# Head attention: the copy of the values out of PSUM changes from ScalarE to VectorE

## The chip, the cores and the metric

The program runs on the 8 cores of one Trainium2 chip, each on two of the 16 batch entries, with no exchange between cores. The metric is the device time in microseconds of the slowest core. Five engines work side by side on a core: TensorE (PE in the rows; its weight loads PEld), VectorE (DVE), ScalarE (ACT), GpSimd (POOL) and SyncE (SP). Each runs its own list of instructions in order and waits on semaphores for the others.

## The reference

A decoder layer in float32: self-attention with rotary positions, an attention with quantised projections, a mixture of experts, each followed by a residual and a layer norm. The change lies in the second:

```python
q = _ln(fp8_linear(ln_out, wq), qln_w, qln_b)      # 8 groups of 2 heads, 128 wide
k = _ln(fp8_linear(ln_out, wk), kln_w, kln_b)
v = fp8_linear(ln_out, wv)                         # no norm on the values
core = gqa(q, k, v)                                # softmax(q k / sqrt(d)) v
qx = _ln(fp8_linear(ln_out, wqx), qxln_w, qxln_b)
kx, vx = split(cond @ w_kv_x.T); kx = _ln(kx, kxln_w, kxln_b)
xout = gqa(qx, kx, vx)
catq = div_clamp_fp8(concat(core, xout), smooth)
x = _layernorm(x + catq @ wproj.T * scale)
```

## The kernel before, in words

The engines' lists are written out by hand: stage A (self-attention), stage L (norm and quantised inputs), stage B (head attention, this change), stage C (experts). Stage B works through 16 halves, h = 0 to 15. A half is two groups of one batch entry, in the self attention (h even) or the cross attention (h odd): 4 query heads, 2 key heads and 2 value heads. For one half, in this order:

- PE projects the queries (`project_q`, L1098, L1099) into `bank_q`, and the keys and values side by side (`project_kv`, for odd halves L1116 to L1118) into one PSUM bank `bank_kv[h % 2]`: keys in columns 0 to 255, values in 256 to 511.
- DVE takes the moments of the six heads (`moments`, or `query_stats` L977 and `key_moments` L983, L987).
- POOL makes the reciprocal roots (`roots`, L853 to L856, four instructions).
- ACT norms the queries (`norm_q`, L910) and the keys (`norm_k`, L917), and copies the values (`keep_v`, L922) from PSUM to `vv[h % 3]` in SBUF.
- PE turns queries and keys (`turn_q` L1126, `turn_k` L1134), ACT keeps them (`keep_qk`, L927, L930), PE makes the scores (`scores`, L1144).
- DVE takes the maxima (`maxima`, L999), ACT the exponentials with their sums (`exps`, L937), DVE the reciprocals of the sums (`sums`, L1004), POOL weighs the probabilities (`weights`, L863).
- PE turns them (`turn_p`, L1153), ACT keeps them (`keep_p`, L943), PE multiplies them with the values (`weigh`, L1160), DVE scales the product (`scaled`, L1009).
- For every two halves DVE rounds to fp8 (`rounding_begins` L644 to L646, `rounding_adds` L1021, `rounding_ends` L1024), PE applies the output projection (`out_product`, L1175), and DVE adds it (`add_out`, L1029).

The halves overlap. In step H each engine does a fixed list over several halves. DVE: `maxima(H)`, then on odd H from 5 `add_out`, then `scaled(H-1)`, on even H from 4 `rounding_adds`, then `sums(H)`, on odd H from 3 `rounding_begins`, then the moments of half H+3 (with `rounding_ends` between them on even H). ACT: `norm_q(H+1)`, `keep_p(H-1)`, `norm_k(H+1)`, `keep_v(H+1)`, `exps(H)`, `keep_qk(H+1)`, and on steps 1, 2, 5 and 6 a weight split (`split_high`, L903). PE: `scores(H)`, on odd H from 5 `out_product`, then `weigh(H-1)`, `turn_q(H+1)`, `turn_k(H+1)`, `project_q(H+3)`, `project_kv(H+3)`, `turn_p(H)`. POOL: `weights(H)`, a split of weights on some steps (L844), `roots(H+3)`.

Step 0 differs: ACT does `exps(0)` ahead of `norm_q(1)` and `norm_k(1)`; DVE does `maxima(0)`, eight instructions of stage L (`lows`, L770), `sums(0)`, `moments(2)`; POOL does `weights(0)` and then `roots(2)`. The steps 14 and 15 are written out behind the loop. `project_kv(h)` waits on PE for `v_kept >= h - 1`, since the bank that it overwrites held the values of half h-2.

Of the kernel before, what the change touches and what calls it, by code (L numbers as in the profile page):

```python
# [38 lines left out]
def ap_bcast(ap, axis, n):  # L39

    a = ap.unsqueeze(axis)
    shape = list(a.shape)
    shape[axis] = n
    return a.to_broadcast(shape)
# [584 lines left out]
XG, XH, XD = 8, 2, 128  # L629
# [153 lines left out]
def stage_b(nc, a, sem, sb, banks, xres, ident, e, a_done):  # L783
# [3 lines left out]
    HALVES = 2 * UNITS  # L787
    HEADS = PH + 2
    bank_q, bank_kv = (banks[0], banks[1]), (banks[2], banks[3])
# [9 lines left out]
    vv = [sb(f"vv{i}", [P, 2, XD], F32) for i in range(3)]  # L799
# [9 lines left out]
    q_normed, k_normed, v_kept = sem("q_normed"), sem("k_normed"), sem("v_kept")  # L809
# [87 lines left out]
    def split_high(act, gp, c):  # L897
        act.wait_ge(e.wc_loaded[gp % 2], 16 * (gp // 2 + 1))
        if gp == 1:
            act.wait_ge(a_done, NB)  # L900
        if gp >= 2:
            act.wait_ge(f_ready, 2 * 2 * NB * (gp - 1))
        act.activation(wc_h[gp % 2][:, c], e.wc_raw[gp % 2][:, c], ACT.Copy).then_inc(wc_high, 1)  # L903

    def scalar(act, meanwhile, at_end):
        def norm_q(h):
            s = h % 2
            act.wait_ge(rstd_ready, h + 1)
            for i in range(PH):
                ins = act.activation(normed[:, s, i, :], bank_q[s][:, i * XD:(i + 1) * XD], ACT.Identity,  # L910
                                     bias=nbias[:, s, i:i + 1], scale=nrstd[:, s, i:i + 1])
            ins.then_inc(q_normed, 1)

        def norm_k(h):
            s = h % 2
            for i in range(2):
                ins = act.activation(normed[:, s, PH + i, :], bank_kv[s][:, i * XD:(i + 1) * XD], ACT.Identity,  # L917
                                     bias=nbias[:, s, PH + i:PH + i + 1], scale=nrstd[:, s, PH + i:PH + i + 1])
            ins.then_inc(k_normed, 1)

        def keep_v(h):
            act.activation(vv[h % 3][:].rearrange("p g d -> p (g d)"), bank_kv[h % 2][:, 2 * XD:4 * XD], ACT.Copy).then_inc(v_kept, 1)  # L922

        def keep_qk(h):
            s = h % 2
            act.wait_ge(turned, 2 * h + 1)
            act.activation(qT[:].rearrange("p h t -> p (h t)"), T_QP[:], ACT.Identity,  # L927
                           bias=e.norm_b[:, s:s + 1], scale=e.norm_w[:, s:s + 1]).then_inc(q_kept, 1)
            act.wait_ge(turned, 2 * h + 2)
            act.activation(kT[:].rearrange("p h t -> p (h t)"), T_KO[:, 0:2 * P], ACT.Identity,  # L930
                           bias=e.norm_b[:, 3 - s:4 - s], scale=e.norm_w[:, 3 - s:4 - s]).then_inc(k_kept, 1)

        def exps(h):
            s = h % 2
            act.wait_ge(max_ready, h + 1)
            for i in range(PH):
                ins = act.activation(probs[:, s, i, :], bank_s[s][:, i * P:(i + 1) * P], ACT.Exp,  # L937
                                     bias=negmax[:, s, i:i + 1], accum_out=psum_[:, s, i:i + 1])
            ins.then_inc(exp_done, 1)

        def keep_p(h):
            act.wait_ge(pT_ready, h + 1)
            act.activation(pT[:, h % 2].rearrange("p h t -> p (h t)"), T_QP[:], ACT.Copy).then_inc(pT_kept, 1)  # L943

        norm_q(0)
        norm_k(0)
        keep_v(0)
        keep_qk(0)
        meanwhile(act)
        for H in range(HALVES + 1):  # L950
            if H == 0:
                exps(0)
            if H == HALVES:
                at_end(act)
            if H + 1 < HALVES:
                norm_q(H + 1)
            if H >= 1:
                keep_p(H - 1)
            if H + 1 < HALVES:
                norm_k(H + 1)  # L960
                keep_v(H + 1)
            if 0 < H < HALVES:
                exps(H)
            if H + 1 < HALVES:
                keep_qk(H + 1)
            if H in highs_at:
                split_high(act, *highs_at[H])
# [25 lines left out]
    def vector(dve, meanwhile, then, at_end):  # L993
        link = Chain(dve, b_dve).link

        def maxima(h):
            s = h % 2
            dve.wait_ge(s_ready, h + 1)
            dve.tensor_reduce(negmax[:, s], bank_s[s][:].rearrange("p (h k) -> p h k", h=PH), AX_X, ALU.max,  # L999
                              negate=True).then_inc(max_ready, 1)  # L1000

        def sums(h):
            dve.wait_ge(exp_done, h + 1)
            dve.reciprocal(precip[:, h % 2], psum_[:, h % 2]).then_inc(recip_ready, 1)  # L1004

        def scaled(h):
            s, gp = h % 2, pair(h)
            dve.wait_ge(o_ready, h + 1)
            dve.tensor_tensor(yb[h // 2 % 2][:, s], bank_s[s][:].rearrange("p (h t) -> p h t", h=PH),  # L1009
                              ap_bcast(e.smooth_r[:, s, gp * PH:(gp + 1) * PH], 2, P), ALU.mult).then_inc(o_used, 1)  # L1010

        def flat(t, s):

            return (t[:] if s is None else t[:, s:s + 1]).rearrange("p s h t -> p (s h t)")

        def rounding_begins(U, s=None):
            dve.wait_ge(o_used, 2 * U + (1 if s == 0 else 2))
            fp8_magic(dve, link, flat(yb[U % 2], s), flat(magic, s))

        def rounding_adds(U, s=None):  # L1020
            link(dve.tensor_tensor(flat(total, s), flat(yb[U % 2], s), flat(magic, s), ALU.add))  # L1021

        def rounding_ends(U, s=None):
            dve.tensor_tensor(flat(catq, s), flat(total, s), flat(magic, s), ALU.subtract).then_inc(cat_ready, 1)  # L1024

        def add_out(U):
            dve.wait_ge(y_ready, U + 1)
            x = xres[:, U % NB, :]
            dve.scalar_tensor_tensor(out=x, in0=T_KO[:, 0:D], scalar=e.out_scale[:, 0:1],  # L1029
                                     in1=x, op0=ALU.mult, op1=ALU.add).then_inc(y_used, 1)  # L1030

        meanwhile(dve)
        moments(dve, 1)
        for H in range(HALVES - 2):
            rounds, adds = (H - 3) // 2, (H - 5) // 2
            if H == 0:
                maxima(0)
                then(dve)
            if H >= 1:
                maxima(H)  # L1040
            if H == 1:
                moments(dve, 3)
            if H % 2 == 1 and adds >= 0:
                add_out(adds)
            if H >= 1:
                scaled(H - 1)
            if H % 2 == 0 and rounds >= 0:
                rounding_adds(rounds)
            sums(H)
            if H == 0:  # L1050
                moments(dve, 2)
            if H % 2 == 1 and rounds >= 0:
                rounding_begins(rounds)
            if H >= 1 and H + 3 < HALVES:
                query_stats(dve, H + 3)
            if H % 2 == 0 and rounds >= 0:
                rounding_ends(rounds)
            if H >= 1 and H + 3 < HALVES:
                key_moments(dve, H + 3)

        maxima(HALVES - 2)
        scaled(HALVES - 3)
        rounding_adds(UNITS - 3)
        sums(HALVES - 2)
        rounding_ends(UNITS - 3)
        rounding_begins(UNITS - 2)
        add_out(UNITS - 3)
        rounding_adds(UNITS - 2)
        rounding_ends(UNITS - 2)
        maxima(HALVES - 1)  # L1070
        scaled(HALVES - 2)
        sums(HALVES - 1)
        add_out(UNITS - 2)
        at_end(dve, 0)
        rounding_begins(UNITS - 1, 0)
        at_end(dve, 1)
        rounding_adds(UNITS - 1, 0)
        rounding_ends(UNITS - 1, 0)
        scaled(HALVES - 1)
        rounding_begins(UNITS - 1, 1)  # L1080
        rounding_adds(UNITS - 1, 1)
        rounding_ends(UNITS - 1, 1)
        at_end(dve, 2)
        add_out(UNITS - 1)

    def tensor(pe, meanwhile, at_end):
# [69 lines left out]
        def weigh(h):  # L1156
            s = h % 2
            pe.wait_ge(pT_kept, h + 1)
            for g in range(2):
                mm = pe.matmul(bank_s[s][:, g * XH * P:(g + 1) * XH * P], vv[h % 3][:, g, :],  # L1160
                               pT[:, s, g * XH:(g + 1) * XH, :].rearrange("p h t -> p (h t)"), start=True, stop=True)
            mm.then_inc(o_ready, 1)
# [507 lines left out]
```

## Time and profile before

| what | us |
|---|---|
| median of 3 runs (lowest to highest) | 282.86 (282.7 to 283.68) |
| the profiled execution, its own time | 282.13 |
| its span on the slowest core, first to last instruction | 280.3 |
| spans of the 8 cores | 279.0 to 280.3 |
| stage B on that core, about | 63 to 173 |

The span lies inside the time; 1.8 us are around it. All rows below are of the slowest core, with times in us from the start of its span. An instruction's row gives its start and its duration up to the acknowledged end. On ACT and DVE the next instruction can start a little before that end, so what one instruction takes of its engine is read from start to start. A bracket at the end of a row gives the idle time ahead of it and what ended it.

### The profile page before, as it was taken

What the parts mean: (1) busy time and instruction counts of PE and PEld (TensorE: products, weight loads), DVE (VectorE), ACT (ScalarE), POOL (GpSimd) and SP (SyncE); (2) the same over time, 40 slices, a digit from 0 to 9 for tenths busy, and PEclk for the clock granted to TensorE, in tenths of its full rate; (3) what the DMA queues carried; (4) which work ended last, traced back from release to release, by engine and by line L of the source; (5) the groups of instructions that cost most, each with busy time, mean ns of one, the idle gap of its engine ahead of it and who ended that gap; (6) DMA issues with size and microseconds to landing.
All of it is one profiled execution on the core that took longest, in us unless ns stands there. A gap on an engine that the chain in (4) does not pass through costs nothing.

```text
span 280.3 us, 5086 instructions; the slowest of 8 cores (279.0 to 280.3 us)
## 1 busy us (share of the span) xinstructions
PE 244.5 (87%) x1628; PEld 210.6 (75%) x1628; DVE 190.3 (68%) x558; ACT 188.7 (67%) x537; POOL 164.0 (59%) x202
## 2 busy tenths in 40 slices
PE   3869988868799899999997757989889999999992
PEld 1448555767678788879886634889889999999991
DVE  1678785888665789898898887465545555555554
ACT  1188985238999999999999654446555666666520
POOL 3086001623769775975656242938776988888822
PEclk9997999979999999999999975599999999999997
DMA  5712800290005999614004002363535675660001
GB/s 132 189 69 81 223 0 0 91 278 8 0 5 138 286 339 328 203 64 75 2 0 75 2 1 57 110 171 115 172 118 163 169 178 170 177 189 24 2 0 37
DMA packets 11147, 31.13 MB, mean 111 GB/s; under 512 B 2545, under 2 KB 4338, under 8 KB 10482
## 3 DMA queue, kind: packets, MB, share of 16 engines
q1 hardware_dynamic: 9280, 19.53, 24.2%
q0 software_dynamic: 1296, 11.01, 14.1%
q10 hardware_dynamic: 546, 0.27, 0.6%
q8 instruction: 13, 0.21, 0.3%
q14 instruction: 12, 0.10, 0.2%
HBM read 32.65 MB, written 0.26 MB: 117 GB/s over the span
## 4 chain that ended last, share of the span: by engine, by line
PE 39%; ACT 25%; DVE 22%; issue 5%; POOL 5%; DMA 1%; POOLq 0%; ACTq 0%; DVEq 0%
ACT sb_b_probs L937 6%; PE bank L1529 5%; PE bank L1531 5%; PE bank L1530 5%; ACT sb_probs L269 4%; ACT sb_normed L910 3%; PE bank L1546 3%; PE bank L1548 3%; PE bank L1547 3%; POOL sb_b_probs L863 3%; PE bank L1144 2%; PE bank L1538 2%; ACT sb_normed L917 1%; ACT sb_pT_h L276 1%; DVE sb_b_magic L645 1%
## 5 line engine op out<-in xcount | busy, mean ns | idle before, releaser
L1319 POOL TENSOR_TENSOR sb_e_wl<-sb_e_raw,sb_e_wh 128x768 fp32r<-128x768 f32 x40 | 74.5, 1871 | 21.0 <-ACT sb_e_wh L1339 19.9
L1529 PE MATMUL bank<-sb_x_h,sb_e_wh 128*128 128x256 f32 x160 | 45.5, 285 | 0.0
L1530 PE MATMUL bank<-sb_x_h,sb_e_wl 128*128 128x256 f32 x160 | 45.3, 283 | 0.0
L1531 PE MATMUL bank<-sb_x_l,sb_e_wh 128*128 128x256 f32 x160 | 45.2, 283 | 0.0
L1379 ACT ACTIVATE sb_e_hid_h<-bank 128x256 fp32r<-128x256 f32 x40 | 15.4, 385 | 36.5 <-DVE bank L1470 35.0
L1339 ACT ACTIVATE sb_e_wh<-sb_e_raw 128x768 fp32r<-128x768 f32 x40 | 33.3, 844 | 0.0
L1529 PEld LDWEIGHTS bank<-sb_x_h,sb_e_wh 128*128 128x128 f32 x160 | 30.8, 192 | 0.0
L1530 PEld LDWEIGHTS bank<-sb_x_h,sb_e_wl 128*128 128x128 f32 x160 | 30.7, 192 | 0.0
L1531 PEld LDWEIGHTS bank<-sb_x_l,sb_e_wh 128*128 128x128 f32 x160 | 30.7, 192 | 0.0
L1472 DVE TENSOR_TENSOR sb_e_hid_l<-bank,sb_e_hid_h 128x256 fp32r<-128x256 f32 x40 | 17.0, 425 | 19.5 <-ACT sb_e_hid_h L1379 19.5
L863 POOL TENSOR_TENSOR sb_b_probs<-sb_b_probs,sb_b_precip 128x256 f32<-128x256 f32 x32 | 21.1, 680 | 12.7 <-DVE sb_b_precip L1004 12.2
L937 ACT ACTIVATE sb_b_probs<-bank,sb_b_negmax 128x128 f32<-128x128 f32 x64 | 23.3, 410 | 4.2 <-DVE sb_b_negmax L999 4.1
L910 ACT ACTIVATE sb_normed<-bank,sb_b_nbias,sb_b_nrstd 128x128 f32<-128x128 f32 x64 | 25.1, 528 | 1.4 <-POOL sb_b_nbias L856 1.4
L1098 PE MATMUL bank<-sb_w,sb_xq_h 128*128 128x512 f32 (+1 forms) x64 | 22.8, 370 | 3.2 <-DVE sb_xq_l L770 3.1
L1470 DVE TENSOR_TENSOR bank<-sb_e_gated,bank 128x256 f32<-128x256 f32 x40 | 17.1, 428 | 11.9 <-PE bank L1538 11.9
L168 POOL TENSOR_SCALAR sb_ln_veps<-sb_ln_mv 128x1 f32<-128x1 f32 x8 | 1.9, 232 | 38.8 <-DVE sb_ln_mv L173 38.8
L1546 PE MATMUL bank<-sb_e_wh,sb_e_hid_h 128*128 128x256 f32 x80 | 22.8, 285 | 0.8 <-DVE sb_e_hid_l L1472 0.8
L1420 DVE TENSOR_TENSOR sb_e_gated<-sb_e_sg,bank 128x256 f32<-128x256 f32 x40 | 16.8, 421 | 8.8 <-ACT sb_e_sg L1366 4.7
L1548 PE MATMUL bank<-sb_e_wh,sb_e_hid_l 128*128 128x256 f32 x80 | 22.6, 283 | 0.0
L1547 PE MATMUL bank<-sb_e_wl,sb_e_hid_h 128*128 128x256 f32 x80 | 22.5, 282 | 0.0
L855 POOL TENSOR_TENSOR sb_b_nrstd<-sb_b_nvar,sb_b_minus_half 128x6 f32<-128x6 f32 x16 | 21.7, 1357 | 1.3
L1099 PE MATMUL bank<-sb_w,sb_xq_l 128*128 128x512 f32 (+1 forms) x64 | 21.2, 351 | 0.0
(199 smaller groups left out, 689.4 us busy)
## 6 DMA issues: line engine op xcount, KB each, us to landing
sb_e_raw<-w_tiles SPq DMA_DIRECT2D x40, 384.0 KB, 3.7
sb_w<-w_pairs POOLq DMA_DIRECT2D x4, 1536.0 KB, 8.6
sb_sel<-sel POOLq DMA_DIRECT2D x1, 2560.0 KB, 12.9
sb_wc_raw<-wc_pairs SPq DMA_DIRECT2D x4, 512.0 KB, 4.2
sb_wp<-wproj_pairs POOLq DMA_DIRECT2D x4, 512.0 KB, 8.0
sb_xT<-xT SPq DMA_DIRECT2D x1, 256.0 KB, 3.8
sb_w_o<-w_oT SPq DMA_DIRECT2D x1, 256.0 KB, 2.6
sb_xres<-x SPq DMA_DIRECT2D x1, 256.0 KB, 4.7
```

The costliest lines, as they stand in the source:

```text
L863: pool.tensor_tensor(probs[:, s, own], probs[:, s, own], ap_bcast(precip[:, s, own], 2, P), ALU.mult).then_inc(p_ready, 1)
L910: ins = act.activation(normed[:, s, i, :], bank_q[s][:, i * XD:(i + 1) * XD], ACT.Identity, bias=nbias[:, s, i:i + 1], scale=nrstd[:, s, i ...
L937: ins = act.activation(probs[:, s, i, :], bank_s[s][:, i * P:(i + 1) * P], ACT.Exp, bias=negmax[:, s, i:i + 1], accum_out=psum_[:, s, i:i ...
L1098: pe.matmul(out, e.x_h[:, b, kind, c, :], w8[gp % 2][:, c, cols], start=(c == 0), stop=False)
L1319: pool.tensor_tensor(w_l[k][:], e.raw[t % RAWS][:], w_h[k][:].bitcast(F32), ALU.subtract).then_inc(w_ready, 1)
L1339: act.activation(w_h[k][:], e.raw[t % RAWS][:], ACT.Copy).then_inc(w_high, 1)
L1529: pe.matmul(bank[:, 0:NT], w_h[k][:, col], e.x_h[:, c, :], start=(c == 0), stop=False)
L1530: pe.matmul(bank[:, 0:NT], w_l[k][:, col], e.x_h[:, c, :], start=False, stop=False)
L1531: mm = pe.matmul(bank[:, 0:NT], w_h[k][:, col], e.x_l[:, c, :], start=False, stop=(c == KC - 1))
L1546: pe.matmul(out, hid_h[p][:, own(b)], wd_h, start=False, stop=False)
L1547: pe.matmul(out, hid_h[p][:, own(b)], wd_l, start=False, stop=False)
L1548: mm = pe.matmul(out, hid_l[p][:, own(b)], wd_h, start=False, stop=(t == TILES - 1))
```

## The change

`keep_v` of halves 1 to 15 leaves ACT's list and enters DVE's, as a copy of the same 128x256 values from the same bank to the same tile. Half 0's stays on ACT. On DVE the copy waits for `k_normed`, the semaphore that ACT raises after its norm of that half's keys in the same bank, so that the two engines read the bank one after the other. It stands ahead of `sums(H)`. `weigh` now also waits for `v_kept`; `project_kv` already did.

```diff
@@ ACT, step H
                 norm_k(H + 1)
-                keep_v(H + 1)
             if 0 < H < HALVES:
                 exps(H)
@@ DVE
+        def keep_v(h):
+            dve.wait_ge(k_normed, h + 1)
+            dve.tensor_copy(vv[h % 3][:].rearrange("p g d -> p (g d)"), bank_kv[h % 2][:, 2 * XD:4 * XD]).then_inc(v_kept, 1)
@@ DVE, step H
             if H % 2 == 0 and rounds >= 0:
                 rounding_adds(rounds)
+            keep_v(H + 1)
             sums(H)
@@ DVE, step 14
         scaled(HALVES - 3)
+        keep_v(HALVES - 1)
         rounding_adds(UNITS - 3)
         sums(HALVES - 2)
@@ PE
         def weigh(h):
             pe.wait_ge(pT_kept, h + 1)
+            pe.wait_ge(v_kept, h + 1)
```

The first place is DVE in step 0, before: the maxima of half 0, stage L's instructions, the reciprocal of `sums(0)`, the moments of half 2, the maxima of half 1.

```order
L999 TENSOR_REDUCE sb_b_negmax<-bank 128x4
L770 SCALAR_TENSOR_TENSOR sb_xq_l<-sb_xq,sb_fold,sb_xq_h 128x128 x8
L1004 RECIPROCAL sb_b_precip<-sb_b_psum 128x4
L977 BN_STATS sb_b_st<-bank 128x6 x4
L983 BN_STATS sb_b_st<-bank 128x6 x2
L987 BN_AGGR sb_b_mv<-sb_b_st 128x2 x6
L999 TENSOR_REDUCE sb_b_negmax<-bank 128x4
```

The same place on DVE in the changed kernel, whose line numbers are a little other:

```order
L998 TENSOR_REDUCE sb_b_negmax<-bank 128x4
L770 SCALAR_TENSOR_TENSOR sb_xq_l<-sb_xq,sb_fold,sb_xq_h 128x128 x8
L1013 COPY sb_vv<-bank 128x256
L1003 RECIPROCAL sb_b_precip<-sb_b_psum 128x4
L976 BN_STATS sb_b_st<-bank 128x6 x4
L982 BN_STATS sb_b_st<-bank 128x6 x2
L986 BN_AGGR sb_b_mv<-sb_b_st 128x2 x6
L998 TENSOR_REDUCE sb_b_negmax<-bank 128x4
```

The copy of half 1's values now stands ahead of the reciprocal and the moments of half 2.

The second place is DVE in an odd step from 5 on (here step 9), before: maxima, the addition of the output projection, the scaling, the reciprocal, the rounding.

```order
L999 TENSOR_REDUCE sb_b_negmax<-bank 128x4
L1029 SCALAR_TENSOR_TENSOR sb_xres<-bank,sb_out_scale,sb_xres 128x256
L1009 TENSOR_TENSOR sb_b_y<-bank,sb_smooth_r 128x512
L1004 RECIPROCAL sb_b_precip<-sb_b_psum 128x4
L644 TENSOR_SCALAR sb_b_y<-sb_b_y 128x1024
```

The same place on DVE in the changed kernel:

```order
L998 TENSOR_REDUCE sb_b_negmax<-bank 128x4
L1032 SCALAR_TENSOR_TENSOR sb_xres<-bank,sb_out_scale,sb_xres 128x256
L1008 TENSOR_TENSOR sb_b_y<-bank,sb_smooth_r 128x512
L1013 COPY sb_vv<-bank 128x256
L1003 RECIPROCAL sb_b_precip<-sb_b_psum 128x4
L644 TENSOR_SCALAR sb_b_y<-sb_b_y 128x1024
```

The copy stands between the scaling and the reciprocal.

## Rows read from the trace of the kernel before

**Rows 1.** Busy time by stretch: us, PE, PEld, DVE, ACT, POOL, PEclk, DMA share, GB/s.

```profile
105.00:115.00 10.00, 9.56 (x67) 8.49 (x66) 9.42 (x35) 10.00 (x32) 7.08 (x12) 1.00 0.84 268
125.00:135.00 10.00, 9.93 (x70) 8.95 (x70) 8.81 (x31) 9.47 (x34) 6.06 (x12) 1.00 0.32 53
```

**Rows 2.** Chain that ended last, 75 to 117 us: start, us on it, what.

```profile
75.11 0.28 ACT sb_vv L922
...
115.82 0.27 ACT sb_vv L922
```

**Rows 3.** The same chain, 121 to 156 us.

```profile
121.39 0.59 DVE sb_b_negmax L999
...
125.11 0.44 PE bank L1153 x2
...
128.22 0.69 DVE sb_b_y L1009
...
132.79 0.59 DVE sb_b_negmax L999
...
144.20 0.59 DVE sb_b_negmax L999
...
155.94 0.69 DVE sb_b_y L1009
```

**Rows 4.** Timeline of DVE, step 0: start, duration, instruction, count.

```profile
71.16 2.18 DVE L770 SCALAR_TENSOR_TENSOR sb_xq_l<-sb_xq,sb_fold,sb_xq_h 128x128 fp32r<-128x128 bf16 x8
73.27 0.17 DVE L1004 RECIPROCAL sb_b_precip<-sb_b_psum 128x4 f32<-128x4 f32 x1
```

**Rows 5.** Timeline of ACT, steps 0 to 2.

```profile
74.23 0.88 ACT L917 ACTIVATE sb_normed<-bank,sb_b_nbias,sb_b_nrstd 128x128 f32<-128x128 f32 x2
...
77.55 1.51 ACT L910 ACTIVATE sb_normed<-bank,sb_b_nbias,sb_b_nrstd 128x128 f32<-128x128 f32 x4 [1.03 <-POOL sb_b_nbias L856]
...
83.51 1.51 ACT L910 ACTIVATE sb_normed<-bank,sb_b_nbias,sb_b_nrstd 128x128 f32<-128x128 f32 x4
...
86.77 0.37 ACT L937 ACTIVATE sb_b_probs<-bank,sb_b_negmax 128x128 f32<-128x128 f32 x1
```

**Rows 6.** Timeline of POOL, the roots of half 2 (first and last instruction).

```profile
75.24 0.26 POOL L853 TENSOR_SCALAR sb_b_nmean<-sb_b_mv 128x6 f32<-128x6 f32 x1 [0.54 <-DVE sb_b_mv L987]
...
77.31 0.20 POOL L856 TENSOR_TENSOR sb_b_nbias<-sb_b_nmean,sb_b_nrstd 128x6 f32<-128x6 f32 x1
```

**Rows 7.** Timeline of ACT, step 3.

```profile
89.79 1.54 ACT L910 ACTIVATE sb_normed<-bank,sb_b_nbias,sb_b_nrstd 128x128 f32<-128x128 f32 x4
...
92.32 0.46 ACT L922 ACTIVATE sb_vv<-bank 128x256 f32<-128x256 f32 x1
92.58 0.46 ACT L937 ACTIVATE sb_b_probs<-bank,sb_b_negmax 128x128 f32<-128x128 f32 x1
```

**Rows 8.** Timeline of DVE, steps 3 and 4: instructions that read PSUM.

```profile
96.25 0.89 DVE L977 BATCH_NORM_STATS2 sb_b_st<-bank 128x6 f32<-128x128 f32 x4
...
97.99 0.66 DVE L999 TENSOR_REDUCE sb_b_negmax<-bank 128x4 f32<-128x512 f32 x1
98.57 0.68 DVE L1009 TENSOR_TENSOR sb_b_y<-bank,sb_smooth_r 128x512 bf16<-128x512 f32 x1
```

**Rows 9.** Groups by line: busy us, mean ns; then idle before.

```profile
L1029 DVE SCALAR_TENSOR_TENSOR sb_xres<-bank,sb_out_scale,sb_xres 128x256 f32<-128x256 f32 x8 | 3.8, 480 | 1.6 <-PE bank L1175 1.6
...
L447 DVE COPY sb_b_qkv<-bank 128x128 f32<-128x128 f32 x1 | 0.3, 278 | 0.0
```

**Rows 10.** Timeline of DVE, step 5.

```profile
104.90 0.69 DVE L1009 TENSOR_TENSOR sb_b_y<-bank,sb_smooth_r 128x512 bf16<-128x512 f32 x1 [0.38 <-PE bank L1160]
105.61 0.18 DVE L1004 RECIPROCAL sb_b_precip<-sb_b_psum 128x4 f32<-128x4 f32 x1
```

**Rows 11.** Timeline of DVE, steps 8 and 9.

```profile
122.48 0.68 DVE L1021 TENSOR_TENSOR sb_b_total<-sb_b_y,sb_b_magic 128x1024 bf16<-128x1024 bf16 x1
123.61 0.18 DVE L1004 RECIPROCAL sb_b_precip<-sb_b_psum 128x4 f32<-128x4 f32 x1 [0.45 <-ACT sb_b_probs L937]
...
128.92 0.18 DVE L1004 RECIPROCAL sb_b_precip<-sb_b_psum 128x4 f32<-128x4 f32 x1
```

**Rows 12.** Timeline of PE, step 8: first product of half 11's keys and values.

```profile
123.11 0.39 PE L1116 MATMUL bank<-sb_wc_h,sb_c_h 128*128 128x512 f32 x1
```

## The prediction, as put on record before the changed kernel ran

> **What bounds the kernel now.** I read three views: the busy time by stretch, the chain that ended last, and the timelines of ACT, DVE, POOL and PE through stage B. By busy time ACT looks like the limit: it is busy for 10.00 of 10 us from 105 to 115, and 9.47 from 125 to 135, where DVE has 9.42 and 8.81 [rows 1]. The chain says where that counts. Between 75 and 117 us it runs mostly through ACT, and five of the value copies lie on it, the first at 75.11 and the last at 115.82, 0.27 to 0.28 us each [rows 2]. From 121 us on no copy lies on it: it is a loop over two steps, from the maxima of an even step at 121.39 to those two steps on at 132.79 and 144.20, 11.40 and 11.41 us [rows 3]. In that loop ACT has only the exponentials of the even step; then come `sums`, POOL's weighing, PE's `turn_p` (second pair at 125.11), `scores`, `out_product` and `weigh`, and from 128.22 DVE alone: `scaled`, `sums`, `rounding_begins`, the moments, the next maxima. So the change takes work from an engine that sets the pace only in the first part, and gives it to one that sets the pace in the second.
>
> **What a copy costs on each engine.** On ACT it takes 0.26 us from start to start, 92.32 to 92.58 [rows 7]. The trace has no copy of 128x256 from PSUM on DVE. Start to start, a 128x128 read of PSUM takes 0.20 us (four take 0.89 with the last's end; one alone has 0.28 [rows 8, 9], so three starts in 0.61), and a 128x512 read takes 0.58 (97.99 to 98.57). On the line between the two, 256 columns are a third of the way: 0.20 + 0.38/3 = 0.33. With 0.01 for its issue I take 0.34. The ends: not under 0.20, what half as many columns take, and not over 0.48, the whole duration of the 128x256 addition from PSUM [rows 9].
>
> The Trainium skill, in "Perfetto Trace Analysis", section "Optimizing Scalar/DVE Operations", speaks against such a move: it gives VectorE about 125 ns of overhead on each PSUM access and ScalarE about 51. By its 125 where my two rows leave 0.07 (0.20 less the 0.13 that a slope of 0.38 us over 384 columns gives 128 of them), a copy would take about 0.39, an estimate, and the sum below would be 2.6 instead of 2.3 us. The trace's DVE rows read lower, and I go by them.
>
> **Step 0: a new wait.** DVE reaches `sums(0)` at 73.27, right behind stage L's eight instructions [rows 4]. In the changed list the copy of half 1 stands ahead of it and waits for `norm_k(1)`, which ACT ends at 74.23 + 0.88 = 75.11 [rows 5]. In later steps this wait is empty, since `sums(H)` waits for `exps(H)`, which follow `norm_k(H+1)` on ACT; in step 0 the exponentials come first. With 0.03 for the semaphore the copy starts at 75.14 and `sums(0)` at 75.48, later by 1.87 + 0.34 = 2.21 us. Queued behind it on DVE are the moments of half 2; for these POOL waits with `roots(2)`, from 75.24 to 77.51 [rows 6], and for those ACT waits with `norm_q(2)`, which starts at 77.55 after 1.03 us of idle [rows 5]. POOL has nothing else to do first that would hide it (its weighing of half 0 waits for `sums(0)` as well). So `norm_q(2)` comes 2.21 late, at 79.76.
>
> ACT gets part of it back before the exponentials of step 4. Two copies are gone ahead of `exps(2)`, 0.52. Also gone are waits: from `norm_q(3)` to `exps(2)` ACT took 86.77 - 83.51 = 3.26 [rows 5], where one step later the same work took 92.58 - 89.79 = 2.79 [rows 7], so 0.47 of it was waiting for others (`turn_p`, the maxima) that are not as late as ACT. PE and POOL are late too, but by less, since PE's `turn_p(0)` had waited for ACT's `keep_qk(1)` and not for POOL. So `exps(2)` is late by 2.21 - 0.52 - 0.47 = 1.22, `exps(3)` by 1.22 - 0.26 = 0.96. From there DVE carries it: `sums(3)`, the first rounding, moments, `maxima(4)`, `exps(4)`, all 0.96 late. The copies of steps 1 to 3 find DVE idle and cost nothing; without that idle each would add 0.34.
>
> **Steps 4 to 8.** In the even steps 4, 6, 8, 10 and 12 the copy falls between `rounding_adds` and `sums(H)`, where DVE waits 0.45 us for the exponentials (step 8 [rows 11]); 0.34 fits, so it costs nothing there, and above 0.45 it would cost the excess. In step 6 I find that gap closed in the trace of before, but `exps(6)` then ends later than DVE's list. In step 5 `scaled(4)` starts at 104.90; at 0.60 start to start DVE could go on at 105.50, and `sums(5)` comes at 105.61 [rows 10], so 0.11 is slack. The copy adds 0.34 - 0.11 = 0.23: 1.19 late. In step 7 the reciprocal waits for `exps(7)` on ACT, which runs without a gap from `exps(6)` and has lost one copy: 1.19 - 0.26 = 0.93.
>
> **The loop and its end.** In the steps 9, 11 and 13 the chain goes from `scaled` at 128.22 straight into `sums` at 128.92 [rows 3, 11]. The copy stands between the two, its keys were normed long before, and nothing covers it: 0.34 each. The reciprocal itself is not what the loop waits for, but the rounding, the moments and the maxima stand behind it. In step 14 the last copy stands behind `scaled(13)` at 155.94 [rows 3], and DVE has the chain from there to the maxima of half 15: 0.34. ACT's four copies in these steps are off the chain: taking them away gives nothing.
>
> Sum: 0.96 + 0.23 - 0.26 + 4 x 0.34 = +2.29 us. Stage C starts on the last output of stage B and has no other start, so all of it is carried to the end. Against the profiled execution that is 282.13 + 2.29 = 284.42. That execution is 0.73 under the median of the runs shown, so I forecast 282.86 + 2.29 = 285.15, rounded 285.2 us, 0.8% slower. The copy's price enters six times: at 0.20 the sum is 1.45 and the time 284.3, at 0.48 (with 5 x 0.03 in the even steps) 3.28 and 286.1.
>
> **Rivals.** Within 0.5%, 1.4 us, a measurement of this kernel can hardly tell a difference.
>
> *Faster: ACT's relief is passed on.* If DVE takes every copy in its idle time, the five copies leave the chain of the first part: 5 x 0.27 = 1.4, 281.5 us. For it speaks that ACT has no gap from 105 to 115 us [rows 1]. Against it stand `norm_k(1)` at 75.11 against `sums(0)` at 73.27, and the closed gap at 128.92. It decides in step 0: only if `norm_q(2)` starts no later than 77.55 can it be so. 6%.
>
> *The late start is made up.* If ACT and its suppliers have more slack in steps 1 to 3 than I find, `exps(4)` is late by nothing, and only copy 4 (0.26) is saved ahead of it: -0.26 + 0.23 - 0.26 + 1.36 = +1.07, 283.9 us. 17%.
>
> *PE waits for the copy.* `project_kv(H+3)` overwrites the bank whose values the copy of the same step reads (half H+1), and waits for it. In step 8 it starts at 123.11 [rows 12]. The copy would start there when `rounding_adds` is through, 122.48 + 0.60 = 123.08, and end about 0.42 later at 123.50, so PE waits some 0.4 us in each of five even steps. I think it hidden: `turn_p` behind it has its second pair held by POOL to 125.11 anyway, and PE then gets there about 0.1 sooner. If it is not, up to 5 x 0.43 = 2.2 come on top: 287.3 us. 13%.
>
> **How the numbers follow.** The likeliest case has 64%, with its own range 284.3 to 286.1. Faster and made up have 23% together, PE's wait 13%. The range 283.5 to 286.9 leaves out the faster case, the far half of PE's, and little else. Faster by over 0.5% (under 281.4) is half of the first rival, 3%; within 0.5% the rest of it, most of the made-up case and the edge of the likeliest, 20%; slower 77%.
>
> **What would show it.** Fifteen DVE copies of 128x256 at 0.33 us start to start, one ACT copy left; the reciprocal of step 0 at about 75.5 and `norm_q(2)` with some 3 us of idle ahead of it; the maxima of steps 8, 10 and 12 apart by 11.74 instead of 11.40; the maxima of half 15 some 2.3 later. Wrong would be: an unmoved `norm_q(2)`, loops of 11.4 or less, or loops well above 11.8, where PE's wait should be looked for first.

## The result: slower by 3.1 us, and the profile after

| what | before | after |
|---|---|---|
| median of 4 runs (lowest to highest), us | 282.9 (282.7 to 283.68) | 286.0 (285.81 to 286.67) |
| ratio to before, 95% interval | | 1.0109 (1.0083 to 1.0134) |
| the profiled execution: time, span of the slowest core, us | 282.13, 280.3 | 286.67, 284.8 |
| spans of the 8 cores, us | 279.0 to 280.3 | 282.3 to 284.8 |

The changed kernel is slower by 1.1%, inside the range forecast and 0.8 us above the forecast itself. The rows below are of core 0, its slowest. That core also lost time to a drop of TensorE's clock, told in the last section; the places shown here behave alike on all cores.

First VectorE in step 0, where [rows 4] showed the reciprocal right behind stage L's eight instructions.

```profile
71.03 2.19 DVE L770 SCALAR_TENSOR_TENSOR sb_xq_l<-sb_xq,sb_fold,sb_xq_h 128x128 fp32r<-128x128 bf16 x8
75.28 0.43 DVE L1013 COPY sb_vv<-bank 128x256 f32<-128x256 f32 x1 [2.07 <-ACT sb_normed L917]
75.62 0.17 DVE L1003 RECIPROCAL sb_b_precip<-sb_b_psum 128x4 f32<-128x4 f32 x1
```

VectorE stands still for 2.07 us until ScalarE has normed half 1's keys, copies, and comes to the reciprocal 2.4 us behind stage L's end. The next two fences, ScalarE and GpSimd in the same step, answer to [rows 5] and [rows 6].

```profile
74.43 0.82 ACT L917 ACTIVATE sb_normed<-bank,sb_b_nbias,sb_b_nrstd 128x128 f32<-128x128 f32 x2
...
79.90 1.51 ACT L910 ACTIVATE sb_normed<-bank,sb_b_nbias,sb_b_nrstd 128x128 f32<-128x128 f32 x4 [3.37 <-POOL sb_b_nbias L856]
```

```profile
77.60 0.26 POOL L853 TENSOR_SCALAR sb_b_nmean<-sb_b_mv 128x6 f32<-128x6 f32 x1 [0.54 <-DVE sb_b_mv L986]
...
79.67 0.20 POOL L856 TENSOR_TENSOR sb_b_nbias<-sb_b_nmean,sb_b_nrstd 128x6 f32<-128x6 f32 x1
```

The wait is passed on as forecast: VectorE's moments, GpSimd's roots, then `norm_q(2)`, which waits 3.37 us where it waited 1.03. The copies themselves, grouped by the tile that they write (duration least, median, most in ns; first and last start):

```profile
L1013 DVE COPY sb_vv<-bank x15: 414/415/426, 75.3 to 160.3; 128x256 f32<-128x256 f32 x15
L922 ACT ACTIVATE sb_vv<-bank x1: 420/420/420, 67.6 to 67.6; 128x256 f32<-128x256 f32 x1
```

Now VectorE in steps 8 to 10, which answers to [rows 11].

```profile
123.79 0.66 DVE L998 TENSOR_REDUCE sb_b_negmax<-bank 128x4 f32<-128x512 f32 x1
124.36 0.68 DVE L1008 TENSOR_TENSOR sb_b_y<-bank,sb_smooth_r 128x512 bf16<-128x512 f32 x1
124.96 0.68 DVE L1024 TENSOR_TENSOR sb_b_total<-sb_b_y,sb_b_magic 128x1024 bf16<-128x1024 bf16 x1
125.68 0.42 DVE L1013 COPY sb_vv<-bank 128x256 f32<-128x256 f32 x1
126.02 0.18 DVE L1003 RECIPROCAL sb_b_precip<-sb_b_psum 128x4 f32<-128x4 f32 x1
...
129.19 0.69 DVE L998 TENSOR_REDUCE sb_b_negmax<-bank 128x4 f32<-128x512 f32 x1 [0.22 <-PE bank L1149]
130.06 0.48 DVE L1032 SCALAR_TENSOR_TENSOR sb_xres<-bank,sb_out_scale,sb_xres 128x256 f32<-128x256 f32 x1 [0.18 <-PE bank L1181]
130.93 0.69 DVE L1008 TENSOR_TENSOR sb_b_y<-bank,sb_smooth_r 128x512 bf16<-128x512 f32 x1 [0.38 <-PE bank L1166]
131.53 0.41 DVE L1013 COPY sb_vv<-bank 128x256 f32<-128x256 f32 x1
131.87 0.17 DVE L1003 RECIPROCAL sb_b_precip<-sb_b_psum 128x4 f32<-128x4 f32 x1
...
135.64 0.66 DVE L998 TENSOR_REDUCE sb_b_negmax<-bank 128x4 f32<-128x512 f32 x1
```

A copy takes 0.34 us from start to start (125.68 to 126.02, 131.53 to 131.87). From the maxima of step 8 to those of step 10 it is 11.85 us, against 11.40 in [rows 3]. In the odd step 9 VectorE has no idle from the scaling (130.93) to the maxima of step 10 (135.64), so the copy there adds to the step. In the even step a thing is new: the maxima of step 9 wait for TensorE's scores (L1149). Why the scores are late is to be seen on TensorE in step 8, which answers to [rows 12].

```profile
125.22 0.40 PE L1104 MATMUL bank<-sb_w,sb_xq_l 128*128 128x512 f32 x1
126.20 0.47 PE L1121 MATMUL bank<-sb_wc_h,sb_c_h 128*128 128x512 f32 x1 [0.59 <-issue]
126.51 0.39 PE L1122 MATMUL bank<-sb_wc_l,sb_c_h 128*128 128x512 f32 x1
...
127.66 0.60 PE L1158 MATMUL bank<-sb_ident,sb_b_probs 128*128 128x128 f32 x4
128.09 1.06 PE L1149 MATMUL bank<-sb_kTb,sb_qTb 128*128 128x128 f32 x8
```

`project_kv(11)` now waits 0.59 us. The trace names no releaser, but the product starts 0.10 us behind the end of VectorE's copy (125.68 + 0.42 = 126.10), which it must wait for. TensorE and VectorE in the same step of before, rows not yet shown:

```profile
121.31 0.66 DVE L999 TENSOR_REDUCE sb_b_negmax<-bank 128x4 f32<-128x512 f32 x1
```

```profile
124.25 0.39 PE L1118 MATMUL bank<-sb_wc_h,sb_c_l 128*128 128x512 f32 x1
124.63 0.91 PE L1153 MATMUL bank<-sb_ident,sb_b_probs 128*128 128x128 f32 x4
125.38 1.06 PE L1144 MATMUL bank<-sb_kTb,sb_qTb 128*128 128x128 f32 x8
```

Counted from the maxima of step 8, the scores of step 9 start at 4.07 us before (125.38 - 121.31) and at 4.30 after (128.09 - 123.79). The chain that ended last of the changed kernel holds the projection that waited, which the chain of before from 121 us on does not. Since the view finds no releaser for that wait, it books the 0.59 us as "issue" and stays on TensorE from there, and the copies of these steps cannot show on it; the rows above decide.

```profile
125.62 0.59 issue
126.20 0.47 PE bank L1121
...
127.12 0.23 PE bank L1121
...
127.82 0.44 PE bank L1158 x4
128.26 0.89 PE bank L1149 x8
...
155.35 0.33 DVE sb_vv L1013
```

The last line is the copy of step 14, on the chain for 0.33 us.

### The profile page after: what moved, and what is told of

It reads as the page before. It is cut to its first block, busy times and chain, and to the rows that moved or that the text cites. A ratio compares the mean times of both kernels' runs of the same rounds, so it can differ in the third digit from the quotient of the medians.

```text
span 284.8 us, 5102 instructions; the slowest of 8 cores (282.3 to 284.8 us)
## 1 busy us (share of the span) xinstructions
PE 247.0 (87%) x1628; PEld 213.5 (75%) x1628; DVE 195.1 (68%) x573; ACT 186.2 (65%) x522; POOL 163.3 (57%) x202
## 4 chain that ended last, share of the span: by engine, by line
PE 57%; DVE 16%; ACT 14%; issue 6%; POOL 4%; DMA 1%; POOLq 0%; ACTq 0%; DVEq 0%
PE bank L1535 5%; PE bank L1537 5%; PE bank L1536 5%; PE bank L1149 5%; PE bank L1166 3%; ACT sb_probs L269 3%; PE bank L1552 3%; PE bank L1103 3%; PE bank L1554 3%; PE bank L1553 3%; PE bank L1104 3%; PE bank L1158 3%; PE bank L1181 2%; ACT sb_b_probs L937 2%; POOL sb_b_probs L863 2%
## 5 line engine op out<-in xcount | busy, mean ns | idle before, releaser
L910 ACT ACTIVATE sb_normed<-bank,sb_b_nbias,sb_b_nrstd 128x128 f32<-128x128 f32 x64 | 24.5, 489 | 3.7 <-POOL sb_b_nbias L856 3.7
```

## The experiments

VectorE's maxima mark each step, so each profile gives the time from step to step as the difference of their starts. The table has the medians over the 8 cores, in us: from step 0 to 1, from 0 to 4, from 8 to 9 (an even step), from 9 to 10 (an odd one), and from 0 to 15. The ratios are of times to before on the same chip, with their 95% intervals. The runs e1 to e10 are told below in this order.

| kernel | ratio | 0 to 1 | 0 to 4 | 8 to 9 | 9 to 10 | 0 to 15 |
|---|---|---|---|---|---|---|
| before | 1 | 7.20 | 27.43 | 5.17 | 6.23 | 91.18 |
| after | 1.0109 (1.0083, 1.0134) | 7.79 | 28.45 | 5.41 | 6.45 | 94.24 |
| e1_first_on_act | 1.0057 (1.0043, 1.007) | 7.21 | 27.18 | 5.41 | 6.45 | 93.13 |
| e2_even_ahead | 1.0058 (1.004, 1.0077) | 7.78 | 28.40 | 5.17 | 6.45 | 93.21 |
| e3_odd_ahead | 1.0049 (1.0032, 1.0065) | 7.78 | 28.40 | 5.41 | 6.12 | 92.95 |
| e4_all_ahead_first_act | 0.9955 (0.9942, 0.9969) | 7.20 | 27.14 | 5.17 | 6.12 | 90.18 |
| e5_only_first | 1.0058 (1.004, 1.0076) | 7.78 | 29.18 | 5.16 | 6.22 | 92.88 |
| e6_first_behind | 1.0055 (1.0034, 1.0075) | 7.08 | 27.05 | 5.41 | 6.45 | 93.06 |
| e7_fillers | 1.0102 (1.0084, 1.012) | 8.64 | 28.61 | 5.40 | 6.45 | 94.38 |
| e8_ahead_fillers | 1.0012 (0.9998, 1.0026) | 8.64 | 28.57 | 5.17 | 6.12 | 91.61 |
| e9_all_ahead_first_behind | 0.9952 (0.9937, 0.9968) | 7.21 | 27.15 | 5.17 | 6.12 | 90.16 |
| e10_last_fillers | 0.9949 (0.9932, 0.9966) | 7.09 | 27.03 | 5.17 | 6.12 | 90.10 |

**Step 0 on ScalarE again.** Only half 1's copy goes back.

```diff
@@ ACT, step H
                 norm_k(H + 1)
+                if H == 0:
+                    keep_v(1)
@@ DVE, step H
-            keep_v(H + 1)
+            if H >= 1:
+                keep_v(H + 1)
             sums(H)
```

> The changed kernel (286.0 us) with one copy moved back: half 1's values are copied by ACT again, as before the change; the other 14 copies stay on DVE ahead of the reciprocal. Theory A (on record: step 0's new wait is carried, about 1.0 us late at the exponentials of step 4): without it the copies of steps 1 to 3 only relieve ACT, so step 4 comes 0.26 early in place of 0.96 late, 1.2 us less: 284.8 us, and the first query norm of step 1 starts again about 7.0 us after the maxima of half 0. Rival C (the late start is made up later anyway): no change, 286.0 us.

The step takes 7.21 us as in before, and the maxima of step 4 come at 27.18, 0.25 earlier than in before. So the wait in step 0 was worth 28.45 - 27.18 = 1.27 us there, and without it ScalarE's relief (0.26 forecast) shows. Theory A held. The ratio falls to 1.0057.

**Even steps: the copy ahead of the scaling.** For halves 3, 5 and so on the copy comes right behind the maxima; the odd steps stay.

```diff
@@ DVE, step H
+            if H >= 1 and H % 2 == 0:
+                keep_v(H + 1)
             if H >= 1:
                 scaled(H - 1)
             if H % 2 == 0 and rounds >= 0:
                 rounding_adds(rounds)
-            keep_v(H + 1)
+            if H == 0 or H % 2 == 1:
+                keep_v(H + 1)
             sums(H)
@@ DVE, step 14
+        keep_v(HALVES - 1)
         scaled(HALVES - 3)
-        keep_v(HALVES - 1)
```

> The changed kernel with the copies of the even steps from 2 on (and of step 14) moved on DVE from behind the scaling and the rounding's addition to ahead of the scaling; steps 0 and odd as in the changed kernel. DVE does the same work, but PE's projection of the next keys and values finds the bank free about 1.2 us earlier. Theory A (on record: even steps' copies fit in DVE's wait for the exponentials and cost nothing; all of the loop's loss is in the odd steps): only step 14 gains, 0.24 to 0.34, so 285.7 us, and the loop from the maxima of step 8 to those of step 10 stays at 11.85 us. Rival B (PE waits in even steps for the copy, and this ends in 0.22 us a step of late scores): five even steps gain 0.22 each as well, 284.6 us, and the loop takes 11.64.

Its TensorE and VectorE in step 8, on core 0:

```profile
122.24 0.39 PE L1124 MATMUL bank<-sb_wc_h,sb_c_h 128*128 128x512 f32 x1
...
124.54 1.06 PE L1152 MATMUL bank<-sb_kTb,sb_qTb 128*128 128x128 f32 x8
```

```profile
120.47 0.66 DVE L998 TENSOR_REDUCE sb_b_negmax<-bank 128x4 f32<-128x512 f32 x1
121.05 0.41 DVE L1013 COPY sb_vv<-bank 128x256 f32<-128x256 f32 x1
...
122.77 0.18 DVE L1003 RECIPROCAL sb_b_precip<-sb_b_psum 128x4 f32<-128x4 f32 x1
```

The same copy, 1.3 us earlier in its step, and TensorE's wait is gone: the scores start 4.07 us behind the maxima (124.54 - 120.47), as in before. The even step is back at 5.17 and the ratio at 1.0058. So theory B held: in the changed kernel TensorE's wait for the copy cost 0.24 us in each even step, and VectorE's time for it nothing, since the reciprocal had been waiting for the exponentials. In step 14 the copy ahead of the scaling brings the time to the maxima of step 15 back to 6.81 us (7.00 in the changed kernel) on the three cores whose clock stays at 1.00 there; on the other five the drop told in the last section makes it 7.22 to 7.48.

**Odd steps: the copy ahead of the scaling.** There VectorE waits 0.38 us for `weigh` before it scales.

```diff
@@ DVE, step H
+            if H % 2 == 1:
+                keep_v(H + 1)
             if H >= 1:
                 scaled(H - 1)
             if H % 2 == 0 and rounds >= 0:
                 rounding_adds(rounds)
-            keep_v(H + 1)
+            if H % 2 == 0:
+                keep_v(H + 1)
             sums(H)
```

> The changed kernel with the copies of the odd steps moved on DVE from behind the scaling to ahead of it, where DVE waits 0.38 us for PE's product with the values; even steps as in the changed kernel. Theory A (0.34 in each of the steps 9, 11, 13 and 0.23 in step 5 is on DVE's path): 1.25 us less, 284.75 us, loop 11.5 us. Rival B (odd steps' copies cost 0.24 each, the rest of the loop's loss is PE's wait in even steps): 0.9 to 1.0 less, 285.0 us, loop 11.62 us. Rival C (the copy is not on the path there): 286.0 us.

Its VectorE in step 9, on core 0:

```profile
126.80 0.49 DVE L1032 SCALAR_TENSOR_TENSOR sb_xres<-bank,sb_out_scale,sb_xres 128x256 f32<-128x256 f32 x1 [0.18 <-PE bank L1184]
127.20 0.42 DVE L1013 COPY sb_vv<-bank 128x256 f32<-128x256 f32 x1
127.67 0.69 DVE L1008 TENSOR_TENSOR sb_b_y<-bank,sb_smooth_r 128x512 bf16<-128x512 f32 x1
128.28 0.17 DVE L1003 RECIPROCAL sb_b_precip<-sb_b_psum 128x4 f32<-128x4 f32 x1
```

The scaling starts 0.87 us behind the addition (126.80 to 127.67), exactly as in the changed kernel's step 9 (130.06 to 130.93), where nothing lay between them but the wait. The copy is covered whole, and the odd step takes 6.12 us: 0.33 less than after, and 0.11 less than before. The loop is 11.53 us, so of the three theories A has the size; how the odd step's time is made up, neither A nor B had. In before the reciprocal started 0.70 behind the scaling [rows 3, 11], here 0.61. Those 0.1 us were a wait for ScalarE's exponentials: in before the last of them end at 128.57 + 0.31 = 128.88, right ahead of the reciprocal at 128.92, and ScalarE's relief has moved them forward.

```profile
128.57 0.31 ACT L937 ACTIVATION_READ_ACCUMULATOR sb_b_probs<-bank,sb_b_negmax 128x1 f32 x1
```

**All of it at once.** Half 1 on ScalarE, all other copies ahead of the scaling.

```diff
@@ ACT, step H
                 norm_k(H + 1)
+                if H == 0:
+                    keep_v(1)
@@ DVE, step H
+            if H >= 1:
+                keep_v(H + 1)
             if H >= 1:
                 scaled(H - 1)
             if H % 2 == 0 and rounds >= 0:
                 rounding_adds(rounds)
-            keep_v(H + 1)
             sums(H)
@@ DVE, step 14
+        keep_v(HALVES - 1)
         scaled(HALVES - 3)
-        keep_v(HALVES - 1)
```

> Half 1's copy on ACT, and all others on DVE ahead of the scaling, in even and odd steps. Theories A and B agree: no copy is left on a path, the loop is back at 11.40 us, and of ACT's relief two copies' time stays (steps 3 and 7), 0.26 each: 282.9 - 0.5 = 282.4 us, a little faster than the kernel before. Rival D (a copy on DVE costs time wherever it stands, since DVE and ACT now read PSUM side by side or POOL's and DVE's instructions slow each other): 283.5 us or more.

This one is faster than before: 0.9955, 1.3 us, where 0.5 was expected; that the odd steps would fall below before's was not. So rival D is refuted, and the wait that the change adds to `weigh`, which this kernel has too, is no cause of the loss. The three causes add up: from step 0 to step 14 the changed kernel has 87.20 us (the sum of its medians), the three runs save 1.25, 1.24 and 1.36 of it one by one, 3.85 together, and with all three it has 83.36. Against before's 84.36 that is 1.0 less, which is ScalarE's relief, given back in steps 3 and 7 (0.28 and 0.25) and in the odd steps (0.11 each).

**Only half 1 on VectorE.** ScalarE keeps halves 2 to 15, so step 0's wait stands without any relief.

```diff
@@ ACT, step H
                 norm_k(H + 1)
+                if H >= 1:
+                    keep_v(H + 1)
@@ DVE, step H
-            keep_v(H + 1)
+            if H == 0:
+                keep_v(1)
             sums(H)
@@ DVE, step 14
         scaled(HALVES - 3)
-        keep_v(HALVES - 1)
         rounding_adds(UNITS - 3)
```

> Half 1's values are copied on VectorE as in the changed kernel; halves 2 to 15 are copied on ScalarE as before. Theory A (the wait of step 0 is carried to the end, and ScalarE's relief and the later copies are separate terms): step 0 costs what VectorE's maxima of step 1 show late, 0.6 us to step 1 and 0.2 to step 2 and 0.85 to step 3, with nothing given back, so the sum to the maxima of step 4 is 28.9 to 29.2 us against 27.4 before, the loop after it is 11.40 us per two steps as before, and the time is 1.3 to 1.8 us above before: 284.6 to 285.1 us where before is 283.27. Theory C (a late start is made up, since ScalarE has slack behind it): the maxima of step 8 and later stand where they stood before, 283.3 us. Theory D (step 0's delay only matters by TensorE's granted clock): like A on cores with a drop below 0.8 in the first 90 us, like C on others.

Theory A held. The maxima of step 4 come 29.18 - 27.43 = 1.75 us late, and those of step 15 still 1.70 late; no core makes it up, and the cores differ by 0.4 at most. Its time, 284.58, is at the low edge of what A expected.

**Half 1 behind the moments.** All fifteen copies on VectorE, but in step 0 nothing of the softmax stands behind the wait.

```diff
@@ DVE, step H
-            keep_v(H + 1)
+            if H >= 1:
+                keep_v(H + 1)
             sums(H)
             if H == 0:
                 moments(dve, 2)
+                keep_v(1)
```

> As the changed kernel, with half 1's copy put behind the moments of half 2 on VectorE in step 0, so that nothing of step 0's softmax on VectorE stands behind its wait for ScalarE. Theory A (only that sums(0) and the reciprocal stand behind the wait costs time): the interval from the maxima of step 0 to those of step 1 is 7.2 to 7.3 us as before instead of 7.8, and the time is 1.2 us under the changed kernel, 285.1 us where before is 283.27. Theory B (it is the copy itself that comes too late, for the PSUM bank that the next projection wants): interval 7.8 us or more, 286.3 us.

VectorE in its step 0 (core 2):

```profile
71.81 0.17 DVE L1003 RECIPROCAL sb_b_precip<-sb_b_psum 128x4 f32<-128x4 f32 x1
...
73.68 0.42 DVE L1013 COPY sb_vv<-bank 128x256 f32<-128x256 f32 x1
76.18 0.69 DVE L998 TENSOR_REDUCE sb_b_negmax<-bank 128x4 f32<-128x512 f32 x1 [2.08 <-PE bank L1151]
```

By the time VectorE comes to the copy the keys are normed, and 2 us of idle follow it. The step takes 7.08 us and the ratio is 1.0055, as with the copy on ScalarE. Theory A held: it was the place in the list that cost, not the engine.

**Spare matmuls where TensorE idles.** This pair and the last run ask about TensorE's clock. The changed kernel and the fast version ("All of it at once") each get ten spare matmuls (products of the identity matrix that nothing reads) in step 0 and ten ahead of the wait in step 14.

```diff
@@ PE, step H
             turn_k(H + 1)
+            if H == 0:
+                keep_busy(bank_s[1], 10)
@@ PE, step 14
         turn_k(HALVES - 1)
+        keep_busy(bank_q[0], 10)
         pe.wait_ge(k_kept, HALVES)
```

> The changed kernel with ten spare matmuls on TensorE in step 0 behind the transposes of half 1's keys, and ten behind those of half 15's, where TensorE else idles for about 2 us. Theory A (some cores lose time there since TensorE's granted clock falls after the idle): the interval from the maxima of step 14 to those of step 15 is 7.0 us on all eight cores (7.48 on three of them without the spare work), step 0 to step 1 is 7.8 on all (9.1 on core 0 without), and the time is 0.3 to 1.3 us under the changed kernel's, 285.0 to 286.0 us where before is 283.27. Theory B (the clock is not the cause): the intervals stay as they are, 286.3 us; the spare matmuls cost up to 0.3 us if they stand in the way of the scores.

> The kernel with half 1's copy on ScalarE and all others on VectorE ahead of the scaling of the weights, with the same spare matmuls. Its intervals without them were even over the cores (6.82 us from step 14 to 15, 7.2 from 0 to 1), so theory A (a clock drop costs time only where TensorE idled near 1.9 us) gives 0 to 0.4 us off by the stretch behind the last maxima (16.89 us, which is 16.49 on most cores of before): 281.5 to 281.85 us where before is 283.27. Theory B (spare work only stands in the way): 281.9 to 282.3 us.

TensorE in step 0 of the second one, on core 1:

```profile
75.00 0.44 PE L1142 MATMUL bank<-sb_ident,sb_normed 128*128 128x128 f32 x2
75.28 2.40 PE L1176 MATMUL bank<-sb_ident 128*128 128x128 f32 x20
77.51 0.60 PE L1161 MATMUL bank<-sb_ident,sb_b_probs 128*128 128x128 f32 x4
```

Ten of them run as twenty passes and hold TensorE for 2.23 us from start to start. TensorE had idled 0.5 to 0.9 us there, so ten were too many, and step 0 is longer in both (8.64), where 7.8 and 7.2 were expected. In the fast version this costs the whole gain: 1.0012 and 283.55 us, above what either theory gave. In the changed kernel it is hidden by step 4 (28.61 against 28.45). In step 14 the spare work fits, and the time from step 14 to 15 is 7.0 us on all eight cores, where the changed kernel has 7.48 on three of them; the time as a whole does not fall, 1.0102 against 1.0109, inside both intervals.

**The best version, and the clock at its end.** All fifteen copies on VectorE, half 1's behind the moments, the others ahead of the scaling; then the same with six spare matmuls in step 15.

```diff
@@ DVE, step H
+            if H >= 1:
+                keep_v(H + 1)
             if H >= 1:
                 scaled(H - 1)
             if H % 2 == 0 and rounds >= 0:
                 rounding_adds(rounds)
-            keep_v(H + 1)
             sums(H)
             if H == 0:
                 moments(dve, 2)
+                keep_v(1)
@@ DVE, step 14
+        keep_v(HALVES - 1)
         scaled(HALVES - 3)
-        keep_v(HALVES - 1)
@@ PE, step 15 (second kernel only)
         out_product(UNITS - 2)
+        keep_busy(bank_q[0], 6)
         turn_p(HALVES - 1)
```

> All fifteen copies stay on VectorE as in the changed kernel, but half 1's stands behind the moments of half 2 and every other one ahead of the scaling of the weights. If the three places found so far (step 0, the even steps, the odd steps) are all that the change cost and do not overlap, the intervals are those of the runs that mended them one by one: 7.1 us from the maxima of step 0 to those of step 1, 5.17 for each even step and 6.12 for each odd one, 11.29 per two steps, and 90.0 us from the maxima of step 0 to those of step 15 (91.2 in before): 281.6 us where before is 283.25. Rival: ScalarE's copy of half 1 was worth keeping and the copy behind the moments comes too late for step 1's projection of half 4's keys and values; then 282.3 us or more.

> The same kernel with six spare matmuls on TensorE ahead of the last transposes of probabilities, where it idles for 1.97 us in before and where its granted clock falls to 0.50 afterwards. Theory A (the stretch from the last maxima to the copy of the logits is 16.49 us on cores on which the clock comes back early and 16.90 on the others): with the spare work the clock is 1.00 from 162 to 168 us, the stretch is 16.5 us or less on all eight cores, and the time falls by 0.3 to 0.5 us. Theory B (VectorE sets that stretch, and the clock with it costs nothing): 16.5 to 16.9 us as before, the time within 0.15 us of the kernel without the spare work.

The first has 281.58 us and 0.9952, and 90.0 to 90.3 us over its cores from step 0 to 15, as the three places added up let expect. It cannot be told from the version with half 1 on ScalarE. The second cannot be told from the first either, 0.9949 with nearly the same interval, and neither theory is shown. TensorE's clock is 1.00 from 162 to 168 us on four of its eight cores only. The stretch from the last maxima to VectorE's copy of the logits (stage C) is 16.46 to 16.48 us on three cores and 16.85 to 16.90 on five, where the first has 16.48 on two and 16.87 to 16.91 on six. Nor do clock and stretch go together: on core 0 the spare work keeps the clock up until it falls later, and the stretch is 16.85 us, against 16.48 without it. What sets the stretch stays open. Core 0 with the spare work (columns as in [rows 1], in stretches of 2 us):

```profile
164.00:166.00 2.00, 1.31 (x7) 0.96 (x6) 1.72 (x5) 0.60 (x1) 1.40 (x2) 1.00 0.01 4
...
170.00:172.00 2.00, 2.00 (x11) 1.85 (x10) 1.32 (x4) 0.00 (x0) 0.00 (x0) 0.50 0.00 0
```

The kernel without the spare work has 0.57 from 164 to 166 us, on the same core:

```profile
164.00:166.00 2.00, 1.86 (x5) 1.41 (x6) 1.97 (x3) 0.08 (x1) 1.53 (x1) 0.57 0.01 4
...
170.00:172.00 2.00, 1.18 (x8) 0.78 (x7) 1.02 (x3) 0.00 (x0) 0.74 (x2) 0.78 0.00 0
```

## Why the prediction was right where it was, and which step failed

The forecast sum was +2.29 us; from the maxima of step 0 to those of step 15 the changed kernel took 94.24 - 91.18 = 3.06 more, and the medians are 3.1 apart. Ahead of this stretch and behind it the cores of one run differ by 1 to 2 us (behind it 118.5 to 119.3 us in before, 118.5 to 119.7 after) and the medians of the two kernels by 0.3, so nothing clear of that spread is added or taken up there. In the table the steps are differences of medians over the cores, so their sum is 3.02.

| step | forecast | measured |
|---|---|---|
| to the maxima of step 4 | +0.96 | +1.02 |
| odd step 5 | +0.23 | +0.22 |
| odd step 7, ScalarE's relief | -0.26 | -0.24 |
| odd steps 9, 11, 13 | 3 x 0.34 = +1.02 | 3 x 0.22 = +0.66 |
| even steps 4, 6, 8, 10, 12 | 0 | +1.18 |
| step 14 | +0.34 | +0.18 |
| sum | +2.29 | +3.02 |

**Right: the wait in step 0 and what is given back.** The reciprocal came at 75.62 (75.48 forecast) and `norm_q(2)` at 79.90 (79.76); counted from the maxima of step 0 both are 2.23 to 2.24 us late as a median over the cores, 2.21 forecast. The delay left when the copies' relief is not counted is 2.21 - 0.47 = 1.74, and the run with only half 1 on VectorE measured 1.75. So the rival that a late start is made up is refuted. That the sums meet so closely is in part luck, for the way there was a little different. In the changed kernel the exponentials of step 2 are 1.12 late (1.22 forecast), but those of step 3 still 1.11 (0.96 forecast): the maxima of step 3 are 1.69 late and hold ScalarE, so the copy that is gone there gives nothing (on core 3 ScalarE waits until 94.49 for maxima that start at 93.76). In the run with only half 1 the exponentials of step 2 are 1.62 late, and 1.75 is reached only with the reciprocal of step 3.

**Right: the copy's price.** It is 0.33 to 0.34 us from start to start where 0.34 was taken from the line between two other reads of PSUM. By the 125 ns of the Trainium skill, "Perfetto Trace Analysis", section "Optimizing Scalar/DVE Operations", it would have been 0.39, an estimate; the measurement lies below, and it decides. That ScalarE does the same copy in less (0.26 [rows 7]) agrees with the order in which that page puts the two engines' overheads on PSUM.

**Failed: the even steps, "so it costs nothing there", and with it "I think it hidden" of TensorE's wait.** The price on VectorE was indeed nothing: the reciprocal of step 8 comes 2.23 us behind the maxima (123.79 to 126.02), before 2.30 (121.31 to 123.61 [rows 11]). But the copy is also what `project_kv` waits for, and I gave that 13% by a margin of 0.1 us that was not there. I had it wait 0.39 us (123.11 to 123.50). Three small terms were missing. `rounding_adds` takes 0.72 us to the next start where I took 0.60 (124.96 to 125.68). TensorE goes on 0.10 behind the copy's end. And its first product then takes 0.31 to the next instead of 0.23 (126.20 to 126.51). Together 0.39 + 0.12 + 0.10 + 0.08 = 0.69. What hides it is the time for which `turn_p` was held by GpSimd in before: its projections were through at 124.25 + 0.23 = 124.48, its four transposes take 0.43, and the scores started at 125.38, so 0.47. The rest, 0.69 - 0.47 = 0.22, is late each time, and the trace has 4.30 - 4.07 = 0.23. The mechanism was on my list, its size and its cover were both a little off, and over five steps that made 1.18 us, the largest term of all.

**Mis-sized: the odd steps.** I put 0.34 on steps 9, 11 and 13 since the reciprocal came at 128.92 behind the scaling at 128.22. Those are 0.70 us, and the scaling takes only 0.60, as I had used in step 5, where I took 0.11 off. The same slack stands in all odd steps, so 0.23 was right for all; the run with the copy ahead of the scaling shows both parts, 0.33 for the copy and 0.11 for the wait that ScalarE's relief ends. So the sentence that taking ScalarE's copies away in these steps "gives nothing" was wrong too, by 0.1 us a step. Step 14 had 0.34 forecast and 0.18 measured. There the scaling starts 1.00 us behind the maxima in before (154.94 to 155.94, core 6) and 0.86 after (158.79 to 159.65, core 0), since the wait for `weigh` ahead of it is 0.17 instead of 0.30; the copy's 0.33 less these 0.14 is 0.19.

**Right in its time only, and in another place: the faster rival.** That VectorE can take every copy in its idle time and ScalarE's relief is passed on was put at 281.5 us and 6%, as five copies of 0.27 us that leave the chain of the first part. With the copies in other places of the same list the time is 281.6 us, but the sum is another one: 0.28 and 0.25 in steps 3 and 7, and 0.11 in each odd step from 5 on but 7.

The two errors had opposite signs (1.18 too little, 0.36 and 0.16 too much), so the forecast was, by luck, nearer to the time than its steps were to the trace. The same holds for the loop of 11.74 us that was to show the mechanism: 11.85 comes near it, but as 0.23 in the even step and 0.22 in the odd one, where the forecast has 0 and 0.34.

## What to carry to other kernels

When work moves to another engine, where it stands in that engine's list decides more than what it costs there: the same fifteen copies made this kernel 1.1% slower behind the scaling and 0.5% faster ahead of it (half 1's behind the moments). Put a moved instruction into a wait that the receiving engine already has (here 0.38 us for `weigh`), never ahead of something urgent while its own input is late, and look up who waits for its output, since a buffer's next writer can turn a copy that is free on its engine into a stall on a third one. A cover of a few tenths of a microsecond needs every duration taken from start to start of the very instruction, and a slack found in one step should be looked for in all its repetitions.

## What the runs showed of the hardware that was not expected

TensorE's granted clock fell on some cores and not on others at the same place. In step 14 of the changed kernel TensorE idles for 1.94 us on core 2 and 1.95 on core 1 until ScalarE has kept the keys. On core 2 the output projection behind that idle, eight matmuls, then takes 1.77 us, on core 1 1.05:

```profile
160.11 1.77 PE L1181 MATMUL bank<-sb_wp,sb_b_catq 128*128 128x256 bf16 x8 [1.94 <-ACT sb_kTb L930]
```

```profile
160.96 1.05 PE L1181 MATMUL bank<-sb_wp,sb_b_catq 128*128 128x256 bf16 x8 [1.95 <-ACT sb_kTb L930]
```

The granted clock of core 2 in that stretch (columns as in [rows 1]):

```profile
160.00:162.00 2.00, 1.89 (x10) 1.48 (x11) 1.87 (x4) 0.05 (x1) 1.18 (x2) 0.57 0.00 0
```

It is 0.57, so mostly the lower of its two levels (1.2 GHz of 2.4), where core 1 has 1.00; the step to the maxima of step 15 is 7.48 and 7.00 us. In before the same idle is 1.80 us on all eight cores, and all stay at 1.00 there. On core 0 of the changed kernel the clock also fell in step 0, behind waits of 0.71 and 0.89 us (on core 1, which stays at 1.00, they are 0.48 and 0.89):

```profile
76.00:78.00 2.00, 1.30 (x6) 1.09 (x7) 1.47 (x11) 0.53 (x2) 1.40 (x4) 0.77 0.00 0
78.00:80.00 2.00, 2.00 (x10) 1.90 (x9) 0.46 (x1) 0.10 (x1) 1.84 (x4) 0.50 0.00 0
```

Its step 0 took 9.09 us against 7.77 to 8.02 on the others; without these 1.3 us core 3, at 284.2 us, and not core 0, at 284.8, would have been the slowest of the profiled run. Spare matmuls in step 14 took the difference between the cores away there, without a gain that the time shows. What decides between two cores with the same idle in step 14 stays open.
